# A small fp32 product in the prologue of a Mamba-2 layer with routed experts, done as three products of split operands

## What was changed

The turned, weighted activations are written twice, as a high part (ScalarE's copy to fp32r) and a low part (VectorE, PSUM minus the high part). B is split in the same way by ScalarE and GpSimd, into the two tiles that held the split dt weights. Each of the 8 products becomes three.

```diff
-        hwT, reset = late("hwT", [P, L]), late("reset", [P, L])
+        hwh = late("hwh", [P, L], F32R)
+        hwl = nc.alloc_sbuf_tensor_at("hwl", [P, L], F32R, offset=place[0])
+        reset = late("reset", [P, L])
+        bth, btl = wdth, wdtl
...
-        s_hw = sem("hwT_out")
+        s_hh, s_hw, s_bh = sem("hwT_hi"), sem("hwT_lo"), sem("bt_split")
...
# gpsimd
             pool.tensor_tensor(rr[:, :], rr[:, :], lnw[:, :], ALU.mult).then_inc(s_ln, 1)
+            pool.wait_ge(s_bh, 1)
+            pool.tensor_tensor(btl[:, :], bt[:, :], bth[:, :], ALU.subtract).then_inc(s_bh, 1)
             ahead_low(2)
...
# tensor
             def ffn_(m):
                 if m == 0:
                     pe.wait_ge(s_hw, 2)
-                    pe.wait_ge(s_bt, 32)
-                return pe.matmul(bank("ffn", m), hwT[:, m * P:(m + 1) * P], bt[:, :], start=False, stop=True)
+                    pe.wait_ge(s_bh, 2)
+                t = slice(m * P, (m + 1) * P)
+                for i, (ht, wt) in enumerate(split_terms(hwh[:, t], hwl[:, t], bth[:, :], btl[:, :])):
+                    mm = pe.matmul(bank("ffn", m), ht, wt, start=False, stop=i == 2)
+                return mm
...
# scalar
                 act.copy(hr[:, m, :], bank("router", m)[:, 0:RA]).then_inc(s_ra, 1)
+            act.wait_ge(s_bt, 32)
+            act.copy(bth[:, :], bt[:, :]).then_inc(s_bh, 1)
             act.wait_ge(s_half, 2)
...
                 made(act, "hT", f)
-                act.copy(hwT[:, f * HALF:(f + 1) * HALF], bank("hT", f)).then_inc(s_hw, 1)
+                act.copy(hwh[:, f * HALF:(f + 1) * HALF], bank("hT", f)).then_inc(s_hh, 1)
...
# vector
+            for f in range(2):
+                dve.wait_ge(s_hh, f + 1)
+                dve.tensor_tensor(hwl[:, f * HALF:(f + 1) * HALF], bank("hT", f), hwh[:, f * HALF:(f + 1) * HALF],
+                                  ALU.subtract).then_inc(s_hw, 1)
             dve.wait_ge(s_half, 3)
             take_T(0)
             take_T(1)
```

## What the kernel has to compute

```python
xn = layernorm(x)                                # x: 1024 tokens x 512
s  = mamba2(xn, in_proj_w, conv_w, ..., out_w)   # 128 heads of 64, 8 groups, state 128
logits  = xn @ W_router.T                        # 8 experts, the best 2 are kept and normed
h       = einsum('nd,erd->ner', xn, A)           # rank 16 for each of 8 experts: 128 columns
hw      = h * combine[:, :, None]
expert  = einsum('ner,eor->no', hw, B) * 2.0     # the second product of the expert path
g  = silu(xn @ W_base.T + b_base + expert)
return x + s * g
```

## Where the time went without the edit

| | |
|---|---|
| time, median of 3 runs | 1661.28 us (1660.75 to 1661.54) |
| profiled execution, its own time | 1661.21 us |
| its span | 1659.5 us |
| TensorE matmul busy | 1632.8 us, 98% of the span |
| VectorE busy | 1362.7 us, 82% |
| ScalarE busy | 1176.1 us, 71% |
| GpSimd busy | 1000.1 us, 60% |

### Its profile

How to read it: one execution, slowest core, us unless ns; L and a number is a source line. 1 busy time by engine, 2 the same in 40 slices (tenths; PEclk the granted TensorE clock), 3 DMA queues, 4 the chain that set the end, 5 groups by cost and what they waited for, 6 DMA issues and landing times.

```text
span 1659.5 us, 28819 instructions
## 1 busy us (share of the span) xinstructions
PE 1632.8 (98%) x9912; PEld 1368.8 (82%) x9912; DVE 1362.7 (82%) x2228; ACT 1176.1 (71%) x2464; POOL 1000.1 (60%) x745
## 2 busy tenths in 40 slices
PE   6999999999999999999999999999999999999998
PEld 6788888888888887888878888888888888788886
DVE  7779985899849998499875998579984999749996
ACT  5278973799638995499836897379963899539981
POOL 5057871588506883178823787158860688417887
PEclk9999999999999999999999999999999999999999
DMA  3163221332122221223213222133212222122241
GB/s 128 52 216 90 84 62 38 121 100 90 52 77 84 90 89 40 102 77 96 64 39 121 90 83 58 33 127 97 96 52 77 83 90 90 39 97 83 89 140 52
DMA packets 78401, 140.58 MB, mean 85 GB/s; under 512 B 18096, under 2 KB 20144, under 8 KB 77104
## 3 DMA queue, kind: packets, MB, share of 16 engines
q1 hardware_dynamic: 78256, 138.73, 25.9%
HBM read 132.41 MB, written 6.30 MB: 84 GB/s over the span
## 4 chain that ended last, share of the span: by engine, by line
PE 75%; ACT 5%; DVE 5%; issue 5%; POOL 4%; POOLq 0%; ACTq 0%; DVEq 0%
PE ps L908 38%; PE ps L937 17%; PE ps L1019 5%; PE ps L1030 5%; PE ps L1008 5%; PE ps L994 3%; ACT lm L1130 2%; DVE acc L1310 2%; ACT lm L1138 1%; DVE lm L1377 1%; POOL gT L794 1%; PE ps L976 1%; POOL sqa L803 1%; POOL oacc L876 1%; DVE ow_r L1402 1%
## 5 line engine op out<-in xcount | busy, mean ns | idle before, releaser
L908 PE MATMUL ps<-xnT_hi_r,wh 128*128 128x512 f32 x1128 | 464.2, 412 | 0.3 <-PEq L48 0.3
L908 PE MATMUL ps<-xnT_hi_r,wl 128*128 128x512 f32 x1128 | 441.6, 392 | 0.0
L908 PE MATMUL ps<-xnT_lo_r,wh 128*128 128x512 f32 x1128 | 440.1, 390 | 0.0
L1130 ACT ACTIVATE lm<-cb,sTg 128x128 f32<-128x128 f32 x1024 | 325.7, 392 | 115.0 <-PE ps L937 115.0
L779 POOL TENSOR_TENSOR xdl<-xdt,sTg 128x512 f32<-128x512 f32 x128 | 161.8, 1264 | 280.7 <-issue 210.0
L1310 DVE SCALAR_TENSOR_TENSOR acc<-ps,cpar,acc 128x1023 f32<-128x1023 f32 (+2 forms) x213 | 272.7, 1280 | 26.9 <-ACT acc L1110 21.9
L908 PEld LDWEIGHTS ps<-xnT_hi_r,wl 128*128 128x128 f32 x1128 | 211.7, 188 | 48.2
L773 POOL TENSOR_TENSOR wl<-wraw,wh 128x512 fp32r<-128x512 f32 x140 | 182.3, 1303 | 107.4 <-ACT wh L1103 107.4
L908 PEld LDWEIGHTS ps<-xnT_hi_r,wh 128*128 128x128 f32 x1128 | 212.5, 188 | 37.9 <-issue 1.9
L908 PEld LDWEIGHTS ps<-xnT_lo_r,wh 128*128 128x128 f32 x1128 | 212.9, 189 | 37.1
L803 POOL TENSOR_TENSOR sqa<-sqa,sqb 128x512 f32<-128x512 f32 x112 | 178.3, 1594 | 98.7 <-ACT sqb L1143 98.7
(11 more groups left out here) (216 smaller groups left out, 3086.5 us busy)
## 6 DMA issues: line engine op xcount, KB each, us to landing
cb<-cum_rows SPq DMA_DIRECT2D x128, 512.0 KB, 3.9
wraw<-wt_in SPq DMA_DIRECT2D x144, 256.0 KB, 3.5
ow<-owt_in SPq DMA_DIRECT2D x8, 2048.0 KB, 7.6
xin<-x_in SPq DMA_DIRECT2D x8, 256.0 KB, 4.5
ffn_factor<-ff SPq DMA_DIRECT2D x8, 256.0 KB, 2.0
xnT_lo<-ffn_factor SPq DMA_DIRECT2D x1, 2048.0 KB, 9.0
xnT_hi<-x_in SPq DMA_DIRECT2D x1, 2048.0 KB, 14.8
out<-th SPq DMA_DIRECT2D x8, 256.0 KB, 2.0
```

The source lines that it names most:

```text
L908: mm = pe.matmul(bank(proj_bank(n, h)), wt[:, n % 3, k * P:(k + 1) * P], xt[:, k, sl(h)], start=i == 0, stop=i == 3 * KT - 1)
L1130: i = act.activation(lm[:, 2 * h + a, chunk(c)], cb[:, a, chunk(cc)], ACT.Relu, bias=sT[:, 0, cc, 2 * p + a:2 * p + a + 1], scale=-1.0)
```

## Measured

The kernel needs nearly the same time, 0.14% more.

The changed kernel takes 1663.26 us (median of 20 runs, 1662.44 to 1665.34); the kernel before takes 1661.27 us (20 runs, 1659.71 to 1662.20). The ratio is 1.0014, with a 95% interval of 1.0008 to 1.0021: about 2.0 us slower by the medians and 2.3 us by the ratio, 0.14%. The 20 runs of the changed kernel fall into two groups: 13 lie between 1662.44 and 1663.46 us, 7 between 1664.00 and 1665.34 us. The profiled execution took 1664.45 us, 1.2 us above the median, and belongs to the upper group; its span is 1662.7 us.

What follows compares the result with a forecast made beforehand. TensorE's order from 34 to 89 us was taken to bound the prologue, with a TensorE-bound loop behind it. Terms -1.3 + 1.4 + 1.2 = +1.3 us gave 1662.6 us, in 8 of 10 cases 1661.0 to 1664.6 us.

Steps and rivals of the forecast that it cites:

- ScalarE's split of the weights: In the prologue, ScalarE's split of the weights was forecast to fall into ScalarE's idle time, adding nothing to the sum.
- The products are cheaper: TensorE from 63.72 us: three split products, 0.70 us, replace one plain product, 0.858 us; eight tiles save 1.3 us.
- GpSimd's subtraction blocks VectorE: Behind GpSimd's multiply ending at 36.79 us: its subtraction shuts out VectorE's next operation, delaying TensorE by 1.2 us.
- VectorE's subtractions stand ahead of TensorE's first product: At 63.72 us TensorE, ready, waits about 1.4 us for VectorE's two PSUM subtractions (1.28 us) making the activations' low half.
- the two terms: The two added delays before TensorE's first product: 1.4 us from VectorE's subtractions and 1.2 us from GpSimd's subtraction.
- a second stretch after the new wait: Risk outside the sum: TensorE at half clock again after its new wait before the first product, adding some 1.5 us.
- The other side that the prediction named: GpSimd's subtraction costs VectorE nothing, TensorE arrives with VectorE's subtractions half done: about 1660.8 us, not slower; no separate chance given.

## Afterwards

### Why the prediction was right, and where its sum was short

**The main cause.** The change makes the kernel 2.0 us slower because of where its two subtractions stand, and not because of the products. With GpSimd's subtraction of the weights moved behind its next piece of work and VectorE's two subtractions of the activations moved ahead of its second SiLU, the same work took 1660.17 us, with 1661.37 us for the kernel before beside it; the changed kernel took 1663.26 us beside 1661.27 us. ScalarE's split of the weights stayed in that run and in the one without subtractions (1660.12 us), so it has no visible part in the loss, as forecast.

**The products are cheaper: right.** The prediction took 0.16 us off each of eight tiles of 128 tokens, 1.3 us. With three products per tile and no subtraction the kernel took 1660.12 us against 1661.08 us, 1.0 us less; the trace shows 2.90 us for four tiles in place of 3.43 us. The medians are 1.0 us apart, but the ratio, 0.9994 (0.9985 to 1.0003), does not secure the sign by itself.

**GpSimd's subtraction blocks VectorE: right, at 1.2 us predicted and 0.96 us in the trace.** The prediction read from the kernel before that the two engines shut each other out, and put a subtraction of GpSimd ahead of a VectorE operation. VectorE's next operation with two operands in SBUF took 2.19 us in place of 1.23 us, and TensorE's wait for the routed activations grew by 0.97 us. With the subtraction moved to a place where VectorE reads PSUM, both went back (1.23 and 2.12 us). The two engines took turns: GpSimd's operation waited for VectorE's, then VectorE's next for GpSimd's. The page "SBUF — State Buffer" of the Trainium skill, section "Who interferes with whom", states a rule for this: a VectorE instruction with two SBUF inputs contends with a GpSimd instruction that reads SBUF, and contention for the port pair that they share is an exclusive lock. By that rule this operation waits, and the trace agrees with its 0.96 us.

**VectorE's subtractions stand ahead of TensorE's first product: right, at 1.4 us predicted and 1.34 us in the trace.** The prediction put the first product 2.6 us later, at 66.3 us, by the two terms together, and it started at 66.30 us, 2.58 us later than before. VectorE reached its two subtractions 1.24 us later than it had reached this place before (0.97 us from GpSimd's subtraction and 0.27 us by which this execution was late at that point already), and they added 1.34 us. That the two terms meet the 66.3 us so closely is in part luck: GpSimd's term was too large by 0.2 us, and the late start, which no part of the change explains, filled the gap. TensorE's wait there is 2.39 us and not the 1.4 us of the prediction, but this is no larger cost, as it was VectorE that set the start of the product. TensorE was there early: in the execution before it had just done eight matmuls at half clock, at 0.43 us each in place of 0.23 us, 1.6 us in all, and in the changed kernel's it had not, so that it was ready at 63.7 us again although it had begun 1.24 us later. Moving only these two subtractions took 1.7 us off, 1661.53 us in place of 1663.26 us.

**The term left out of the sum is the half-clock stretch on the products.** The prediction named it as a risk, a second stretch after the new wait at some 1.5 us, and forecast the case without it. The granted clock was 0.51 from 67.1 to 70.5 us in the changed kernel's profiled execution: the four tiles took 4.44 us, and the same 12 products took 2.90 us at full clock in the kernel with both subtractions moved, so 1.5 us was lost. The same happened with the plain product behind the same wait (5.23 us for four, in place of 3.43 us) and with only GpSimd's subtraction moved (clock 0.50 from 66 to 69 us). The size was right. It was not a second stretch, though: the kernel before and the changed kernel have one each in these traces, and its place differs. Ahead of the new wait it should cost little, since TensorE is early there by 2.39 us (argued from that wait, and not measured by itself); behind the wait nothing hides it. So the sum for the changed kernel's trace, to the mixer's first matmul, is: 0.27 us of later start, 0.97 us and 1.34 us from the two subtractions, 1.01 us for the first four tiles (4.44 less 3.43), less 0.67 us for the rest, which holds the last four tiles; that is 2.92 us, and the trace has 92.43 less 89.51, 2.92 us.

**What stays open** is how much of the 2.0 us between the medians is the stretch. The profiled execution, 1664.45 us, is one of the 7 of 20 that took 1664.00 us or more. An estimate from its rows: without the 1.5 us it would have taken 1662.9 us, which lies among the other 13 runs (1662.44 to 1663.46 us). So the stretch may fall on the products in some executions only, which no second trace of this kernel shows. Filling TensorE's wait with 20 idle transposes left no stretch on the products and left the median at 1663.43 us, but another stretch, ahead of the filler, made it end late, and the products began 0.8 us after their operands were there. Nor is the split between the two subtractions settled. Each median less that of the kernel before beside it is +2.0 us for the changed kernel, +0.7 us with GpSimd's subtraction moved, +0.5 us with VectorE's moved, and -1.2 us with both: moved alone they give back 1.3 and 1.5 us, and together 3.2 us, where the interval of each ratio is 1.5 us to either side.

**The range and the side.** 1662.6 us was forecast and 1663.26 us measured: 0.7 us short, in a range of 1661.0 to 1664.6 us. The terms, 1.3 us saved and 2.6 us added, were seen as -1.0 us (the run without subtractions) and about +3 us (from there to the changed kernel, with what the stretch adds in it). The other side that the prediction named, GpSimd's subtraction at no cost and about 1660.8 us, is out: that subtraction cost 0.96 us.

### What to carry to other kernels

When a product is split into cheaper ones, the splits go onto the engines that feed it, and their places in those engines' orders decide the outcome. Ask of each added operation which wait it stands ahead of, and look for idle time of that engine at an earlier place: here 1.12 us of waiting for a tanh stood one operation away. Here a subtraction on GpSimd, 1.30 us by itself, cost VectorE 0.96 us beside work with two SBUF operands; beside work out of PSUM it cost nothing visible.

### What the runs showed of the hardware

- A plain fp32 product of 128x128 by 128x512 costs TensorE 0.858 us from start to start, an fp32r product 0.23 us; so three are cheaper than one, by 0.13 to 0.16 us.
- TensorE's granted clock was at its half level, 1.2 in place of 2.4 GHz, for one stretch of some 3.4 us in seven of the eight prologues traced, and for two in the eighth, each behind one of its waits; which wait it was differed between the profiled kernels: behind the 2.10 us before `hs` (59 to 62 us), behind the 2.39 us before the first product (67.1 to 70.5 us), behind 3.07 and 3.10 us before `hs`, and behind waits of only 0.8 to 0.9 us at 36 to 37 us in three traces. The page "TensorE: Matmul & The Clock Gate" of the Trainium skill, section "What's actually happening", says that this gating of the clock knows only these two levels; the distances of 0.43 and 0.23 us between the starts of equal matmuls agree.
- The wait before a stretch does not fix whether it comes: behind 3.07 us before `hs` the clock stayed full in the changed kernel's trace and fell in that of the kernel with only VectorE's subtractions moved.
